# Two-layer masked attention on one core: loops written out, q/k biases in the evictions, a second residual buffer, odd heads normalised from PSUM

## The diff under test

- The loops are gone: all 34 steps are written out for every engine, and VectorE's register that counted score tiles is a constant in each wait.
- Layer 1's q/k biases are no longer added by a matmul with a row of ones; `bias_qk` is added in the two evictions that split q and k into parts. The weights are scaled by 16 in place of 256, q and k keep that scale, and the exponential's scale and the negated maximum take it out.
- `x_res` has two buffers, used by alternate units, with a load and a store semaphore each.
- The odd heads' product with v is no longer copied out of PSUM by ScalarE; VectorE normalises it from the bank `pv`. The odd heads are normalised first. The even heads' product with v comes later in the step.
- Slots of other work move, and the mask patterns change: in layer 0 TensorE lays 17 masks per unit in place of 16, in layer 1 11 in place of 10 (the last unit keeps its 29).

```diff
-W_SCALE = 256.0
+W_SCALE = 16.0
+S_SCALE = W_SCALE * W_SCALE
-EVEN_PV_AT = ((5, 1), (6, 1))
+EVEN_PV_AT = ((6, 0), (6, 3))
-ODD_EVICT_AT = (3, 0)
-EVEN_EVICT_AT = (7, 1)
+EVEN_EVICT_AT = (6, 3)
-NORMALISE_AT = ((5, 1), (6, 0))
+NORMALISE_AT = ((5, 2), (5, 3))
-LAID_BY = ('TSSSTSSSTSTSSTTSTTSSTTSTSSSTTTTT', 'SSSTSSSTSSSTSTSSTTSTSSSTSSSTSSST', 'SSSTTTTTTTTTTTTTTTTTTTTTTTTTTTTT')
+LAID_BY = ('TSSSTSSSSTTTTTSTTSTSTSTSSSTSTTTT', 'SSSTSSSSSSTTSSTSTSTTSSSTSSTSSSTT', 'SSSTTTTTTTTTTTTTTTTTTTTTTTTTTTTT')
...
-def run_steps(engine, step, change=14):
-    for t in range(-1, 2):
-        step(Step(t))
-    with engine.Fori(1, change // 2) as i:
-        step(Step(0, i, 0))
-        step(Step(1, i, 0))
-    for t in range(change, 18):
-        step(Step(t))
-    with engine.Fori(9, 14) as i:
-        step(Step(0, i, 1))
-        step(Step(1, i, 1))
-    for t in range(28, UNITS + 1):
+def run_steps(step):
+    for t in range(-1, UNITS + 1):
         step(Step(t))
...
-        x_res = sb("x_res", [PARTS, TILES, DIM], F32)
+        x_res = [sb(f"x_res{n}", [PARTS, TILES, DIM], F32) for n in range(2)]
...
-            if (s, q) == ODD_EVICT_AT and t.has(-1) and by_vector == bool(PV_BY_VECTOR[t.layer(-1)]):
-                take_pv(engine, t, -1, 1)
...
-                nc.scalar.activation(high(m), work[m % 2][:], ACT.Copy, scale=1.0 / W_SCALE).then_inc(qk_hi_done, 1)
+                if t.layer(2):
+                    op = nc.scalar.activation(high(m), work[m % 2][:], ACT.Identity, bias=bias_qk[:, m:m + 1])
+                else:
+                    op = nc.scalar.activation(high(m), work[m % 2][:], ACT.Copy)
+                op.then_inc(qk_hi_done, 1)
...
-                dve.reg_add(tiles_asked, tiles_asked, 1)
                 dve.wait_ge(mask_made, 1)
-                dve.wait_ge(score_q_ready, tiles_asked)
+                need(dve, score_q_ready, t.count(32, 1, 4 * s + q + 1))
...
             def normalise(t, d, g):
                 need(dve, recip_spread[g], t.count(16, d + 1))
-                need(dve, raw_done, t.count(2, d, g + 1))
+                if g:
+                    need(dve, pv_done, t.count(4, d + 1))
+                else:
+                    need(dve, raw_done, t.count(1, d + 1))
                 heads = heads_of(t, d, g)[:]
-                nc.vector.tensor_tensor(heads, heads, recip[g][:], ALU.mult).then_inc(heads_done, 1)
+                nc.vector.tensor_tensor(heads, pv[:] if g else heads, recip[g][:], ALU.mult).then_inc(heads_done, 1)
...
-                    nc.vector.scalar_tensor_tensor(low(m), work[m % 2][:], 1.0 / W_SCALE, high(m),
-                                                   ALU.mult, ALU.subtract).then_inc(qk_lo_done, 1)
+                    bias = bias_qk[:, m:m + 1] if t.layer(2) else 0.0
+                    nc.vector.scalar_tensor_tensor(low(m), work[m % 2][:], bias, high(m),
+                                                   ALU.add, ALU.subtract).then_inc(qk_lo_done, 1)
...
-                    need(pe, raw_done, t.count(2, d, g))
+                    if g:
+                        need(pe, raw_done, t.count(1, d + 1))
+                    else:
+                        need(pe, heads_done, t.count(2, d, -1))
...
-                    biased = n == 5 and t.layer(2) == 1
                     last = nc.tensor.matmul(work[m % 2][:], w[:, k, PARTS * m:PARTS * (m + 1)], ht[:, k, :],
-                                            start=(n == 0), stop=(n == 5 and not biased))
-                    if biased:
-                        last = nc.tensor.matmul(work[m % 2][:], bias_rows[:, PARTS * m:PARTS * (m + 1)], ones_h[:],
-                                                start=False, stop=True)
+                                            start=(n == 0), stop=(n == 5))
```

More of the change, by code:

```diff
@@ L40 @@
 STACK = 3 * HEAD
-W_SCALE = 256.0
+W_SCALE = 16.0
+S_SCALE = W_SCALE * W_SCALE
 ROOT = float(HEAD) ** 0.5
-MASKED = -1.0e9 * ROOT
+MASKED = -1.0e9 * ROOT * S_SCALE
 EPS = 1e-5
-CONSTS = 16 * 15
-QK_AT = ((2, 2), (2, 3), (3, 0), (3, 1), (3, 3), (4, 1), (4, 2), (4, 3))
+CONSTS = 16 * 9
+QK_AT = ((2, 2), (2, 3), (3, 0), (3, 2), (3, 3), (4, 0), (4, 2), (4, 3))
 QK_HIGH_AT = ((3, 0), (3, 3), (4, 1), (5, 0))
-QK_LOW_AT = ((3, 1), (4, 0), (4, 2), (5, 1))
+QK_LOW_AT = ((3, 0), (4, 0), (4, 1), (5, 1))
 V_AT = ((5, 0), (5, 2), (5, 3), (6, 0))
 ODD_PV_AT = ((0, 1), (1, 0))
-EVEN_PV_AT = ((5, 1), (6, 1))
+EVEN_PV_AT = ((6, 0), (6, 3))
 SUMS_AT = (2, 0)
[L53 to L58, removed]
-ODD_EVICT_AT = (3, 0)
-EVEN_EVICT_AT = (7, 1)
-V_EVICT_AT = ((5, 2), (6, 0))
+OUT_AT = ((6, 3), (7, 0), (7, 2), (7, 3))
+CENTRE_AT = ((6, 2), (7, 0), (7, 3), (7, 3))
+UNIT_AT = ((6, 1), (6, 1), (6, 1), (6, 1))
+SCALE_AT = ((6, 1), (6, 2))
+FINISH_AT = ((6, 3), (7, 2))
+EVEN_EVICT_AT = (6, 3)
+V_EVICT_AT = ((5, 2), (6, 1))
 SUMS_EVICT_AT = (2, 0)
@@ L65 @@
 TURN_HIGH_AT = ((0, 1), (1, 2))
[L66 to L69, removed]
+TURN_LOW_AT = ((1, 0), (1, 3))
+ODD_MAX_AT = (0, 2)
+ODD_NEGATE_AT = (0, 2)
+EVEN_MAX_AT = (6, 2)
 EVEN_NEGATE_AT = (6, 2)
 RECIPROCALS_AT = (3, 1)
-NORMALISE_AT = ((5, 1), (6, 0))
-STATS_AT = ((2, 2), (2, 2))
+NORMALISE_AT = ((5, 2), (5, 3))
+STATS_AT = ((2, 0), (2, 3))
 MOMENTS_AT = (3, 3)
-RESULT_STATS_AT = ((0, 2), (0, 3))
-RESULT_MOMENTS_AT = (1, 2)
+RESULT_STATS_AT = ((0, 3), (1, 2))
+RESULT_MOMENTS_AT = (2, 0)
 V_BY_VECTOR = (0, 0)
@@ L80 @@
 K_BANKS = 3
-LAID_BY = ('TSSSTSSSTSTSSTTSTTSSTTSTSSSTTTTT', 'SSSTSSSTSSSTSTSSTTSTSSSTSSSTSSST', 'SSSTTTTTTTTTTTTTTTTTTTTTTTTTTTTT')
-POOL_CONSTS = 10
+LAID_BY = ('TSSSTSSSSTTTTTSTTSTSTSTSSSTSTTTT', 'SSSTSSSSSSTTSSTSTSTTSSSTSSTSSSTT', 'SSSTTTTTTTTTTTTTTTTTTTTTTTTTTTTT')
+POOL_CONSTS = 9
 STACK_DMAS = 3 * 16
@@ L93, with __init__ @@
 class Step:
-    def __init__(self, c, i=None, layers=None):
-        self.c, self.i, self.layers = c, i, layers
+    def __init__(self, c):
+        self.c = c
     def has(self, d):
-        return self.i is not None or 0 <= self.c + d < UNITS
+        return 0 <= self.c + d < UNITS
     def layer(self, d):
-        return self.layers if self.i is not None else (self.c + d) // BATCH
+        return (self.c + d) // BATCH
     def parity(self, d):
@@ L108, in count @@
     def count(self, per_unit, d, extra=0):
-        least = per_unit * (self.c + d) + extra
-        return least if self.i is None else self.i * (2 * per_unit) + least
+        return per_unit * (self.c + d) + extra
     def next(self):
-        return Step(self.c + 1, self.i, self.layers)
+        return Step(self.c + 1)
     def unit(self, d):
-        return self.c + d if self.i is None else self.i * 2 + (self.c + d)
+        return self.c + d
 def by_vector(t, h):
-    return t.i is None and t.c == UNITS - 1 and h >= 4
+    return t.c == UNITS - 1 and h >= 4
 def pattern(t):
-    return LAID_BY[2 if t.i is None and t.c == UNITS - 1 else t.layer(0)]
+    return LAID_BY[2 if t.c == UNITS - 1 else t.layer(0)]
 def laid_by(t, n):
@@ L149, in need @@
 def need(engine, semaphore, value):
-    if not isinstance(value, int) or value > 0:
+    if value > 0:
         engine.wait_ge(semaphore, value)
-def run_steps(engine, step, change=14):
-    for t in range(-1, 2):
-        step(Step(t))
-    with engine.Fori(1, change // 2) as i:
-        step(Step(0, i, 0))
-        step(Step(1, i, 0))
-    for t in range(change, 18):
-        step(Step(t))
-    with engine.Fori(9, 14) as i:
-        step(Step(0, i, 1))
-        step(Step(1, i, 1))
-    for t in range(28, UNITS + 1):
+def run_steps(step):
+    for t in range(-1, UNITS + 1):
         step(Step(t))
@@ L206, in build @@
         bias_v_cols = sb("bias_v_cols", [PARTS, HALVES, PARTS], F32)
[L207 to L210, removed]
+        bias_in = sb("bias_in", [PARTS, QK_TILES], F32)
+        bias_qk = sb("bias_qk", [PARTS, QK_TILES], F32)
         ones_f = sb("ones_f", [PARTS, PARTS], F32)
@@ L280, in build @@
         x_loaded = sem("x_loaded")
-        res_loaded = sem("res_loaded")
-        stored = sem("stored")
+        res_loaded = [sem(f"res_loaded{n}") for n in range(2)]
+        stored = [sem(f"stored{n}") for n in range(2)]
         pair_stacked = [sem(f"pair_stacked{j}") for j in range(PAIRS)]
@@ L295, in build @@
         qk_ready, qk_hi_done, qk_lo_done = sem("qk_ready"), sem("qk_hi_done"), sem("qk_lo_done")
-        rows_cleared, bias_split, bias_spread = sem("rows_cleared"), sem("bias_split"), sem("bias_spread")
+        bias_scaled, bias_spread = sem("bias_scaled"), sem("bias_spread")
         bias_turned, bias_joined = sem("bias_turned"), sem("bias_joined")
@@ L332, in take_v, with take_pv @@
             op.then_inc(v_done, 1)
-        def take_pv(engine, t, d, g):
-            need(engine, pv_done, t.count(4, d, 2 * (g + 1)))
-            dst = heads_of(t, d, g)[:]
+        def take_pv(engine, t, d):
+            need(engine, pv_done, t.count(4, d, 2))
+            dst = heads_of(t, d, 0)[:]
             op = engine.activation(dst, pv[:], ACT.Copy) if engine is nc.scalar else engine.tensor_copy(dst, pv[:])
```

(88 more changed lines are left out.)

## The computation

```python
def attend(h, wq, wk, wv, bq, bk, bv):              # per sample and head
    q, k, v = h @ wq + bq, h @ wk + bk, h @ wv + bv # layer 0 has no q/k/v biases
    s = (q @ k.T) / sqrt(32)                        # masked where adj == 0
    return softmax(s) @ v

h = relu(layernorm(x))
o = attend(h, ...layer 0...) @ w_proj + b_proj
x = x + o + layernorm(o) * gamma + beta
h = relu(layernorm(x))
x = x + attend(h, ...layer 1...) @ Wo + bo
```

## Baseline

| | |
|---|---|
| time, median of 3 | 1419.09 us (1417.48 to 1419.35) |
| profiled execution, its own time | 1418.46 us |
| its span, instructions | 1416.7 us, 29865 |
| TensorE matmul (PE) busy | 1322.8 us, 93% |
| VectorE (DVE) busy | 1087.3 us, 77% |
| ScalarE (ACT) busy | 1152.2 us, 81% |
| GpSimd (POOL) busy | 1153.9 us, 81% |
| chain of work that ended last | PE 74%, issue 8%, DVE 5%, ACT 5%, POOL 4% |

### One profiled run, no edit

One profiled execution on the slowest core, in us unless ns is written; L12 is line 12 of the kernel. 1 busy time (PEld: TensorE's weight loads), 2 busy tenths in 40 slices (PEclk: granted clock), 3 DMA queues, 4 the chain that ended last, 5 costly groups with the idle time before them and its releaser, 6 DMA issues.

```text
span 1416.7 us, 29865 instructions
## 1 busy us (share of the span) xinstructions
PE 1322.8 (93%) x7562; PEld 587.7 (41%) x7562; DVE 1087.3 (77%) x3013; ACT 1152.2 (81%) x2142; POOL 1153.9 (81%) x798
## 2 busy tenths in 40 slices
PE   4899999999999999999999899999999999999974
PEld 1334444444434444444444344444444444444322
DVE  4877888888878788888888877777877777777741
ACT  2388888888878788888889789898998989998850
POOL 4188798989989899899999888788887878898770
PEclk9899999999999999999999999999999999999997
DMA  6222232342332332232333143333233333322111
GB/s 178 75 61 78 61 98 77 96 105 77 77 94 82 91 105 82 73 94 84 91 106 101 42 123 93 96 105 90 79 89 95 83 91 104 105 77 65 58 46 61
DMA packets 104593, 123.62 MB, mean 87 GB/s; under 512 B 20512, under 2 KB 70688, under 8 KB 104480
## 3 DMA queue, kind: packets, MB, share of 16 engines
q1 hardware_dynamic: 104480, 122.47, 31.9%
HBM read 54.01 MB, written 17.30 MB: 50 GB/s over the span
## 4 chain that ended last, share of the span: by engine, by line
PE 74%; issue 8%; DVE 5%; ACT 5%; POOL 4%; DMA 1%; SPq 1%; DVEq 0%; ACTq 0%; POOLq 0%
PE pv L900 15%; PE score_k L876 14%; PE score_q L886 13%; PE work L936 10%; PE work L951 5%; PE score_k L875 5%; PE work L967 4%; PE work L913 4%; ACT prob L630 3%; PE work L920 2%; POOL half_sum L508 2%; DVE unused L689 1%; POOL prob_sum L512 1%; DVE x_res L742 1%; PE work L959 1%
## 5 line engine op out<-in xcount | busy, mean ns | idle before, releaser
L689 DVE CUSTOM_DVE_ANT_0 unused<-score_q,mask_q 128x512 bf16<-128x512 f32 x1024 | 683.9, 685 | 244.8 <-PE score_q L886 215.1
L630 ACT ACTIVATE prob<-score_k 128x512 f32<-128x512 f32 x1024 | 582.8, 590 | 127.2 <-PE score_k L876 126.1
L508 POOL TENSOR_TENSOR half_sum<-prob 128x1024 f32<-128x1024 f32 x252 | 600.8, 2384 | 61.9 <-ACT prob L630 39.7
L512 POOL TENSOR_TENSOR prob_sum<-half_sum 128x512 f32<-128x512 f32 x252 | 337.2, 1338 | 107.1 <-PE work L913 89.8
L876 PE MATMUL score_k<-stack 97*128 97x512 f16 x1024 | 392.6, 384 | 17.1 <-ACT score_k L605 12.8
L886 PE MATMUL score_q<-stack 96*128 96x512 f16 x1024 | 392.7, 384 | 16.9 <-DVE row_max L689 15.4
L605 ACT ACTIVATE score_k<-mask_k 128x512 f32<-128x512 bf16 x589 | 351.6, 600 | 17.7
L900 PE MATMUL pv<-prob,v 128*32 128x512 f32 x2048 | 253.3, 614 | 2.8 <-DVE x_res L720 2.8
L876 PEld LDWEIGHTS score_k<-stack 97*128 97x128 f16 x1024 | 99.6, 97 | 212.3 <-issue 99.3
L875 PE MATMUL score_k<-mask_k,ident_b 128*128 128x512 bf16 x435 | 165.8, 381 | 2.8 <-ACT prob L630 2.6
L886 PEld LDWEIGHTS score_q<-stack 96*128 96x128 f16 x1024 | 100.9, 98 | 130.1 <-DVE row_max L689 47.3
(11 more groups left out here) (90 smaller groups left out, 1366.6 us busy)
## 6 DMA issues: line engine op xcount, KB each, us to landing
stack<-qk_parts SPq DMA_DIRECT2D x384, 128.0 KB, 2.4
x_in<-x SPq DMA_DIRECT2D x32, 512.0 KB, 5.9
recip<-recip_rows SPq DMA_DIRECT2D x64, 256.0 KB
x_res<-x SPq DMA_DIRECT2D x32, 512.0 KB, 3.9
x<-x_res SPq DMA_DIRECT2D x16, 512.0 KB, 3.0
out<-x_res SPq DMA_DIRECT2D x16, 512.0 KB, 3.2
prob<-w_qkv SPq DMA_DIRECT2D x2, 768.0 KB, 7.2
prob<-adj SPq DMA_DIRECT2D x1, 1024.0 KB, 7.7
```

The source lines that it names most:

```text
L508: pool.tensor_tensor(half_sum[:], prob[:, h, 0:2, :], prob[:, h, 2:4, :], ALU.add).then_inc(half_done, 1)
L512: pool.tensor_tensor(prob_sum[:, h, :], half_sum[:, 0, :], half_sum[:, 1, :], ALU.add).then_inc(sum_done, 1)
L630: nc.scalar.activation(prob[:, s, q, :], score_k[(4 * s + q) % K_BANKS][:], ACT.Exp, scale=1.0 / ROOT).then_inc(prob_done, 1)
L689: nc.vector.tensor_tensor_reduce(out=unused[:, q % 2, :], in0=score_q[q % 2][:], in1=mask_q[:, q, :], scale=1.0, scalar=-3.0e38, op0=ALU.a ...
```

## Measured

Faster: a run takes 2.2% less time than it did.

The changed kernel takes 1386.88 us (1386.26 to 1389.39) against 1418.28 us (1417.33 to 1419.35) of the kernel before in the same series: ratio 0.9783, 95% interval 0.9769 to 0.9798, 31 us less. The profiled execution took 1386.97 us.

A forecast was written before the change was run, and what follows sets the result against it. TensorE was taken as the bound. 1419.1 - 24.2 (bias matmuls) + 11.8 (masks) - 28 (loop seams) - 3.7 (start wait) = 1375 us; with 3 us back for waits, 1378 us, range 1362 to 1398.

The forecast's parts named there:

- Loop seams: Ends of loop iterations: idle time and low clock cost TensorE about 3 us each; eleven removed gain 25 to 33, taken as 28 us.
- The check by whole stretches ("nearer 2.3"): TensorE's busy time over the two loop stretches, 514.60 of 530 and 503.50 of 520 us, puts an iteration's end nearer 2.3 us.
- Bias matmuls: q/k bias products: 64 matmuls leave TensorE, gaining 24.2 us; the bias operand goes into evictions that run anyway.
- 3.7 us at the start: Ahead of the first unit: the wait added by the bias chain goes, gaining 3.7 us.
- Masks: New patterns have TensorE lay one more per unit in 31 of 32 units: 31 x 0.381 = 11.8 us lost.
- TensorE work counts almost in full: Straight steps around the layer change: TensorE busy 98.55 of 100 us, so work removed should shorten the kernel almost in full.
- The second residual buffer: Said to lie off TensorE's path, so nothing was counted for it.
- Written-out code fetched too late: Way to slower: doubled instructions stall 33 steps at 3 us, adding 66 us, about 1437 us; slower by over 0.2%: 0.07.
- moved slots and the normalising: 3 us given back for waits in the moved slots; nothing counted for ScalarE's odd-head eviction, held off TensorE's path.

## Review

### Why the prediction was right in direction and 9 us too fast

The forecast was 1378 us (1362 to 1398), from TensorE as the bound and three terms: bias matmuls removed, masks added, loop seams removed. Measured were 1386.9 us. The main cause of the measured gain is the loops, and of them VectorE's alone: written out on VectorE only, the old kernel took 1398.3 us against 1419.8, and on all engines 1400.6 us. The other two parts that gained, in the order in which they were added: biases in the evictions 10.8 us, the second residual buffer 5.2 us (3.3 us of it seen at the layer change). The rest of the change (slots, mask patterns, the odd heads normalised from PSUM) brought nothing more: the changed kernel took 1386.9 us (1386.3 to 1389.4), the old one with the three parts alone 1384.5 us (1382.8 to 1385.9).

- **Loop seams, forecast 28 us: the seams were real, their price and number were too large.** The prediction saw idle time and a low clock around the end of an iteration and charged about 2.5 to 3 us to each of eleven. Measured were 19.2 us with every engine's loops written out. Loops of 6 and 5 iterations jump back nine times, not eleven. At these nine VectorE did nothing for 27.3 us with no semaphore named, and TensorE, which waits for the row maxima, lost less. By the lengths of the steps, with VectorE alone written out, it was 2.0 us at two jumps of layer 0, 3.5 us at the three where the granted clock fell to half (1.2 of 2.4 GHz) for 3.4 us, and 1.0 to 1.5 us at the four of layer 1: 19.3 us together. The one seam that was priced was of the dearest kind. The check by whole stretches ("nearer 2.3") put down to the loops what isn't theirs: the stretch from 760 to 1280 us holds the step at the layer change, with 6.9 us of idle time and 6.8 us at half clock, and the second residual buffer bears on that step.
- **Bias matmuls, forecast 24.2 us plus 3.7 us at the start: the step that missed most.** It multiplied 64 by the 0.378 us of the row, which runs from a matmul's start to its end. Matmuls overlap: the next one started 0.216 us later, and with the bias matmul done twice 64 more cost 13.7 us, 0.214 us each. Of the 0.86 us per step that the four give up, some 0.22 us came back: the weight load for the third q/k tile waits 0.54 us for VectorE to evict the bank, where it waited 0.28 us. At the start 1.8 us were gained, not 3.7: a wait of 2.4 us for the columns of v's bias stands where that for the q/k bias rows stood. Biases in the evictions were worth 10.8 us with the start included. The bias operand was not free either: VectorE's eviction took 748 ns with it and 687 without, 0.24 us per step for four. The page "TensorE: Matmul & The Clock Gate" of the Trainium skill keeps the two apart in "Single matmul latency" and "Back-to-back issue gap": 379 ns and 216 ns for 512 columns by its formulas at the faster clock. This case's 378 ns, and 214 to 216 ns from start to start, agree. The second section means its 216 ns for an isolated matmul and gives about 131 ns for a stream of weight loads and matmuls; the stream here, with a weight load for each matmul, kept 214 to 216 ns, and the measurement decides.
- **Masks, forecast 11.8 us lost.** The price was again the matmul's length instead of its spacing (0.21 us), and in layer 0 fewer masks brought a longer wait for VectorE's projection eviction in their place. With the old mask patterns put back the changed kernel took 1385.2 us, 1.7 us less and within the scatter. So "TensorE work counts almost in full" held in layer 1 (0.20 us per mask) and failed in layer 0, where a step with one mask matmul less was 0.27 us longer. The claim rested on TensorE busy for 98.55 of 100 us; most of the missing 1.45 us is a wait at the step's end for VectorE's projection eviction, and with the old patterns that wait was 11.9 us over the whole changed kernel in place of 2.8. The old patterns also lay other masks, so what one matmul less does by itself is not shown.
- **The second residual buffer, forecast 0.** The claim was that it lies off TensorE's path. It does in all steps but the one at the layer change, which, with loops and biases changed, took 48.5 us with one buffer and 44.8 us with two: one buffer forced the finishing of the last layer-0 unit into earlier slots, where ScalarE waited 4.9 us for GpSimd and laid TensorE's mask late. The rows of these waits (4.6 us of ScalarE, 4.9 us of TensorE) stood in the trace of the kernel before.
- **Written-out code fetched too late, 1437 us, did not come.** With every loop written out TensorE was idle 0.7 us in a step of layer 0, as in the odd steps of the loop. (The sum was wrong too: 66 us added to the time before, with the bias, mask and start terms kept, give about 1469 us.)

The errors had both signs: 9 us too much for the loops and 17 us too much for the biases (27.9 against 10.8), against 12 us too much loss for masks, moved slots and the normalising together (14.8 forecast, 2.4 measured) and 5 us left out for the buffers. That the forecast came within 9 us is in part luck: 26 us of error one way met 18 us the other way.

What stays open: why VectorE's next instruction takes 2.8 to 4.0 us after a jump back when ScalarE's, in a loop over the same two steps, takes 0.25 us. A wait for code fits: at each of the nine jumps one 8 KB packet on an instruction queue lies between VectorE's branch and its next instruction, and none does where a loop is left. The section "Control Flow Timing" of the Trainium skill's page "Advanced Engine Details and Errata" gives a compare-and-branch as about 108 ns. VectorE's 0.11 us where a loop is left agrees, its jumps back do not. No run changed the size of VectorE's loop body, so size is not tested as the cause. By itself it doesn't sort the engines: the trace has 364 to 391 instructions of VectorE in an iteration, 286 to 297 of ScalarE and some 1100 of TensorE, which works on behind its own jumps. Nor were the moved slots and the normalising from PSUM run by themselves.

### What to carry to other kernels

- Price a matmul by the distance from its start to the next one's start. The mean length in the rows counts the overlap twice: here 0.378 us against 0.216 us. Then ask what waits at the end of that step: in layer 0 mask patterns with a matmul less made the step no shorter.
- A loop on one engine can stall all, as VectorE's did here: look for idle time put down to "issue" on every engine at the iteration's end, and write out that engine's stream first. Writing out VectorE's alone brought 21.5 us, 19.3 of them at the nine seams.
- The steady step isn't the whole kernel: the step at the layer change took 49.7 us where its neighbours took 42.7 and 40.0, and its waits stood in the trace.

### What was not expected of the hardware

Nine jumps back cost VectorE 27.3 us of idle time, 3.0 us each, with one 8 KB packet of instructions in each gap, and the other engines' jumps cost TensorE nothing that a run could show. Behind five of them, in layer 0, TensorE stood still for 1.44 to 1.51 us; in three cases 3.4 us at half clock followed, in two none did. In layer 1, where it waited 1 us or less, none did.
